# Message stage of a graph network: one-hots in one VectorE instruction, weights moved onto the messages by GpSimd

## The edit

- VectorE builds the one-hots of all 16 items of a half in one `tensor_tensor` (128 x 2048, `is_equal`). They are plain ones and zeros, with no weight. Both inputs, `iota_col` and `dl_tab`, are in SBUF.
- GpSimd multiplies the message by its edge weight after the SiLU (`weigh`: one `tensor_tensor` of 128 x 2048 and a copy of 16 weights into the last column, in place of the column of ones). TensorE waits for this.
- The shift of 6 of the 16 items moves to GpSimd, with the row read from an SBUF copy of it; VectorE keeps 10.
- VectorE scales and shifts half q+2 in the round of half q, for which it was half q+1.
- The two memsets of the column of ones are gone, and two semaphores of the batch norm block are one.

```diff
-        BY_VECTOR = 8
+        BY_VECTOR = 10
...
-        def build(eng, q, u):
-            col = q * HALF + u
-            return eng.tensor_scalar(onehot[:, q % 2 * HALF + u, :], iota_col[:], dl_tab[:, col:col + 1],
-                                     weight_tab[:, col:col + 1], ALU.is_equal, ALU.mult)
+        def weights_of(q):
+            return weight_tab[:, q * HALF:(q + 1) * HALF]
...
             @block.gpsimd
             def _(pool):
+                def shift(q):
+                    pool.wait_ge(s_scaled, q + 1)
+                    m = msg[q % MSGS][:, BY_VECTOR:HALF, 0:F]
+                    nc.gpsimd.tensor_tensor(m, m, over_w(z_shift_sb, HALF - BY_VECTOR), ALU.add).then_inc(s_pool_bn, 1)
+
+                def weigh(q):
+                    pool.wait_ge(s_msg, q + 1)
+                    m = msg[q % MSGS]
+                    nc.gpsimd.tensor_tensor(m[:, :, 0:F], m[:, :, 0:F], over_f(weights_of(q), HALF), ALU.mult)
+                    nc.gpsimd.tensor_copy(m[:, :, F], weights_of(q)).then_inc(s_weighted, 1)
+
+                shift(0)
+                shift(1)
                 for q in range(HALVES):
-                    if q >= 2:
-                        pool.wait_ge(s_prod, items0 + (q - 1) * HALF)
-                    for u in range(BY_VECTOR, HALF):
-                        last = build(nc.gpsimd, q, u)
-                    last.then_inc(s_pool_onehot, 1)
+                    weigh(q)
+                    if q + 2 < HALVES:
+                        shift(q + 2)
...
                 def shift(q):
                     dve.wait_ge(s_scaled, q + 1)
-                    m = msg[q % MSGS][:, :, 0:F]
-                    nc.vector.tensor_tensor(m, m, over_w(z_shift, HALF), ALU.add).then_inc(s_bn, 1)
+                    m = msg[q % MSGS][:, 0:BY_VECTOR, 0:F]
+                    nc.vector.tensor_tensor(m, m, over_w(z_shift, BY_VECTOR), ALU.add).then_inc(s_bn, 1)
...
                     if q >= 2:
                         dve.wait_ge(s_prod, items0 + (q - 1) * HALF)
-                    for u in range(BY_VECTOR // 2):
-                        build(nc.vector, q, u)
-                    if q + 1 < HALVES and q >= 1:
-                        scale(q + 1)
-                    for u in range(BY_VECTOR // 2, BY_VECTOR):
-                        last = build(nc.vector, q, u)
-                    last.then_inc(s_onehot, 1)
-                    if q + 1 < HALVES and q >= 1:
-                        shift(q + 1)
+                    nc.vector.tensor_tensor(onehot[:, q % 2 * HALF:(q % 2 + 1) * HALF, :], over_w(iota_col[:], HALF),
+                                            over_f(dl_tab[:, q * HALF:(q + 1) * HALF], HALF), ALU.is_equal).then_inc(s_onehot, 1)
+                    if q + 2 < HALVES:
+                        scale(q + 2)
+                        shift(q + 2)
...
                     act.wait_ge(s_bn, q + 1)
+                    act.wait_ge(s_pool_bn, q + 1)
...
-                    pe.wait_ge(s_msg, q + 1)
+                    pe.wait_ge(s_weighted, q + 1)
                     pe.wait_ge(s_onehot, oh0 + q + 1)
...
-                        if u == BY_VECTOR:
-                            pe.wait_ge(s_pool_onehot, q + 1)
```

More of the change, by code:

```diff
@@ L1603, in _ @@
                 act.wait_ge(s_dl, 16 * HALVES)
-        s_v, s_root, s_wide, s_silu, s_exp, s_sums = (sem(n) for n in ("bn_steps", "bn_root", "bn_wide", "bn_silu", "bn_exp", "bn_sums"))
+        s_v, s_root, s_wide, s_exp, s_sums = (sem(n) for n in ("bn_steps", "bn_root", "bn_wide", "bn_silu_and_exp", "bn_sums"))
         mean, var, scale_r, shift_r = (rows[:, k, :] for k in (RT0, RT1, RT2, RT3))
@@ L1635, in _ @@
                 step(nc.vector.tensor_scalar(score_tab, score_tab, wide[:, 0, F:SCW], wide[:, 1, F:SCW], ALU.mult, ALU.add))
-                for b in (ring, zbuf.rearrange("p h u f -> p (h u) f")):
-                    nc.vector.memset(b[:, :, F:SCW], 1.0)
-                dve.wait_ge(s_exp, 1)
+                dve.wait_ge(s_exp, 2)
                 step(nc.vector.scalar_tensor_tensor(weight_tab[:], score_tab, HUGE, weight_tab[:], ALU.min, ALU.mult))
@@ L1647, in _ @@
                 act.wait_ge(s_v, 16)
-                nc.scalar.activation(score_tab, score_tab, ACT.Silu).then_inc(s_silu, 1)
-                act.wait_ge(s_silu, 1)
+                nc.scalar.activation(score_tab, score_tab, ACT.Silu).then_inc(s_exp, 1)
+                act.wait_ge(s_exp, 1)
                 nc.scalar.activation(score_tab, score_tab, ACT.Exp).then_inc(s_exp, 1)
@@ L1666, in gnn_kernel @@
         s_z, stored = s_zout, 16 * (HALVES // 2)
-        s_scaled, s_bn, s_msg, s_pool_onehot, s_read = (sem(n) for n in (
-            "msg_scaled", "msg_bn", "msg_ready", "msg_pool_onehot", "msg_group_read"))
+        s_scaled, s_bn, s_pool_bn, s_msg, s_weighted, s_read = (sem(n) for n in (
+            "msg_scaled", "msg_bn", "msg_pool_bn", "msg_silu", "msg_weighted", "msg_group_read"))
         no = 5
@@ L1674, in gnn_kernel @@
         MSGS = len(msg)
-        BY_VECTOR = 8
+        BY_VECTOR = 10
         GW = M_GROUP * SCW
         z_scale, z_shift = bank[7][:, 0:F], bank[7][:, SCW:SCW + F]
+        z_shift_sb = wide[:, 1, 0:F]
         group_sums, all_sums = psum[:, 0:M_BANKS, 0:GW], psum[:, :, 0:GW]
```

## What the kernel has to compute

```python
exp_e = jnp.exp(_silu(_bn(hihj @ Wf + bf, f_gamma, f_beta)))
we = weight[src] * exp_e
sum_w_exp = jax.ops.segment_sum(we, dst, num_segments=N)
a = we / sum_w_exp[dst]
z = jnp.einsum('ed,hdk->ehk', hihj, Wg) + bg
z = _silu(_bn(z, g_gamma, g_beta))
msg = (a[:, :, None] * z).reshape(E, -1)
h = jax.ops.segment_sum(msg, dst, num_segments=N)
out = _bn(h, n_gamma, n_beta) + x
```

## Baseline

| | before |
|---|---|
| time, median of 3 runs | 12969.89 us (12963.03 to 12983.18) |
| the profiled execution: span | 12952.1 us |
| busy over the span: PE, DVE, ACT, POOL | 4921.0, 3468.1, 3218.0, 8422.9 us |
| 12300 to 12500 us (message stage): PE, DVE, ACT, POOL busy | 171.90, 200.00, 132.55, 198.39 us |
| granted TensorE clock in that stretch | 1.00 |

### Its profile

One profiled execution on the slowest core, in us unless ns is written; L12 is line 12 of the kernel. 1 busy time (PEld: TensorE's weight loads), 2 busy tenths in 40 slices (PEclk: granted clock), 3 DMA queues, 4 the chain that ended last, 5 costly groups with the idle time before them and its releaser, 6 DMA issues. The chain is left out here.

```text
span 12952.1 us, 95253 instructions
## 1 busy us (share of the span) xinstructions
PE 4921.0 (38%) x19461; PEld 2917.6 (23%) x19461; DVE 3468.1 (27%) x8112; ACT 3218.0 (25%) x7260; POOL 8422.9 (65%) x8885
## 2 busy tenths in 40 slices
PE   1222222342222233333334533334354333333587
PEld 0000000120000001111111323323343233333466
DVE  4000000110000112000000311111235666566799
ACT  3233333332323333223333300000012000001265
POOL 5666666556666664666666566666655666666698
PEclk5555555565555555555555555555566555555699
DMA  3222222222222222222222111111114444444444
GB/s 99 68 69 68 70 67 69 61 80 68 68 70 68 69 68 84 69 69 70 69 69 69 54 46 46 46 47 46 46 40 119 136 136 136 133 138 142 134 162 136
DMA packets 676226, 1070.51 MB, mean 83 GB/s; under 512 B 150819, under 2 KB 518699, under 8 KB 648827
## 3 DMA queue, kind: packets, MB, share of 16 engines
q0 software_dynamic: 329072, 676.05, 19.9%
q10 hardware_dynamic: 247712, 225.10, 5.4%
q1 hardware_dynamic: 98955, 163.50, 3.8%
HBM read 904.63 MB, written 161.05 MB: 82 GB/s over the span
## 5 line engine op out<-in xcount | busy, mean ns | idle before, releaser
L436 POOL DMA_INDIRECT big<-table_parts,tile_cols x4689 | 4462.6, 952 | 2469.2 <-issue 1407.4
L576 PE MATMUL psum<-big 128*128 x4992 | 2087.9, 479 | 4367.4 <-issue 3996.3
L436 POOL DMA_INDIRECT big<-ptable,tile_cols x1563 | 1518.8, 972 | 838.0 <-issue 465.9
L436 POOL DMA_INDIRECT big<-table,tile_cols x1563 | 1486.8, 951 | 737.4 <-issue 462.4
L576 PEld LDWEIGHTS psum<-big 128*128 128x128 bf16 x4992 | 515.6, 103 | 5639.2 <-issue 5639.2
L534 ACT ACTIVATE big<-big,ones 128x2048 bf16<-128x2048 bf16 x312 | 624.4, 2001 | 4672.7 <-PE psum L576 2337.1
L527 ACT ACTIVATE big<-iota_col,dl_tab 128x128 bf16<-128x128 f32 x4992 | 1491.0, 386 | 32.7 <-PEq L694 12.0
L1575 PE MATMUL psum<-acc,big 128*128 x3328 | 891.6, 437 | 1480.5 <-issue 886.9
L644 PE MATMUL psum<-big 128*128 x3328 | 852.8, 393 | 1378.0 <-issue 1294.8
L556 DVE TENSOR_REDUCE acc<-psum 128x128 f32<-128x384 f32 (+1 forms) x196 | 109.7, 560 | 4270.3 <-PE psum L579 1379.1
L1575 PEld LDWEIGHTS psum<-acc,big 128*128 128x128 f32 x3328 | 730.2, 309 | 1641.7 <-issue 1631.4
(11 more groups left out here) (296 smaller groups left out, 4175.7 us busy)
## 6 DMA issues: line engine op xcount, KB each, us to landing
big<-dl_rows ACTq DMA_DIRECT2D x104, 1024.0 KB
zrows<-big ACTq DMA_DIRECT2D x104, 1024.0 KB
big<-zrows SPq DMA_DIRECT2D x104, 1024.0 KB
big<-table_parts,tile_cols POOLq DMA_INDIRECT x4689
table_parts<-big SPq DMA_DIRECT2D x42, 672.0 KB, 3.5
big<-table,tile_cols POOLq DMA_INDIRECT x1563
big<-ptable,tile_cols POOLq DMA_INDIRECT x1563
ptable<-big SPq DMA_DIRECT2D x14, 455.0 KB, 4.0
```

The costliest lines, as they stand in the source:

```text
L436: pool.indirect_dma_start(out=slots[:, t % (groups * GT), 0:width], out_offset=None, in_=tab, in_offset=bass.IndirectOffsetOnAxis(ap=idx_t ...
L576: last = nc.tensor.matmul(held, m, rows_t, start=False, stop=False, skip_group_check=True)
```

## Measured

Change in run time: +0.77%.

The changed kernel took 13067.61 us (median of 4 runs, 13057.34 to 13071.13), the kernel before 12966.46 us (median of 4 runs, 12954.92 to 12983.18). The ratio is 1.0077, 95% interval 1.0063 to 1.0091: slower by 101 us.

What follows compares the result with a forecast made beforehand. VectorE's one-hots and GpSimd's work were taken to run in turn: 5.5 + 2.28 + 0.3 us, 8.1 us a half against 6.43; 104 times 1.67 us (174) plus 5 us on 12970 gave about 13147 us, range 13085 to 13230.

Steps and rivals of the forecast that it cites:

- Both engines were full before: Message stage of the kernel before: VectorE busy 200.00 and GpSimd 198.39 of 200 us, about 6.43 us a half.
- The one-hots and GpSimd's work come one after the other, and the scale and shift don't: Message stage: the one-hots, both inputs in SBUF, exclude GpSimd's work; scale and shift, one input in PSUM, overlap it.
- The length of a half: Message stage: GpSimd's 5.5 us, one-hots' 2.28 us and 0.3 us make 8.1 us, against 6.43 us before.
- the weighing: GpSimd's multiply in each half of the message stage, put at 3.86 us, 2048/896 of an earlier GpSimd instruction.
- GpSimd's shift: GpSimd's shift in each half of the message stage, put at 1.52 us, 768/896 of an earlier instruction.
- The one-hots: VectorE's one-hot instruction in each half of the message stage, put at about 2.28 us, added to GpSimd's time.
- handovers: Handovers and semaphores between the engines in each half of the message stage, put at 0.3 us.
- The first weighing: Start of the message stage: the first weighing adds about 5 us before TensorE can start.
- the other side: Message stage: the engines don't block each other; about 6.15 us a half, 12946 us; no chance of its own given.

## Afterwards

### Why the prediction was right and where it was wrong

The main cause of the measured outcome is that VectorE and GpSimd exclude each other. The new one-hot instruction of VectorE reads both its inputs, the node column and the table of destinations, from SBUF; while it runs, GpSimd's instructions stand, and while one of them runs, it stands. The weighing is GpSimd's multiply of a half of the messages by the edge weights. GpSimd's own 5.4 us a half and the one-hots' 2 us add up to 7.41 us, where a half had taken 6.44 us, and 104 halves make about the measured 101 us (12966.46 to 13067.61 us). In the trace the stage itself grew by 96 us, from 693.4 to 789.5. With only the node column moved to PSUM, so that the one-hot instruction has one SBUF input, the kernel took 12936.57 us, 26 us less than the kernel before (12962.73 us beside it). With the scale's row moved from PSUM to SBUF as well, and the node column left in SBUF, it took 13280.09 us. The operand's place decides, and not GpSimd's weighing or VectorE's instruction by itself.

- **Both engines were full before.** The prediction took this from 200.00 and 198.39 us busy of 200. It held: a half was 6.44 us in the timeline, and both engines showed hardly any idle time in it. Busy time can hold standing, but little of it here: GpSimd's one-hots took 783 ns at the least and 818 ns on average, and eight times the difference is 0.3 us a half, an estimate of the most that it stood.
- **The one-hots and GpSimd's work come one after the other, and the scale and shift don't.** This was the core of the forecast, read from an earlier stage, where the same VectorE instruction took 2.29 us beside GpSimd and 1.03 us alone. It held in this stage: the one-hots show 3.6 us with both inputs in SBUF and 2.29 us with one in PSUM; the scale, with one input in PSUM, took 2.28 us beside a running GpSimd, and 5.70 us once its row came from SBUF. The reading from the earlier stage was cruder than it looked: beside the same three GpSimd instructions VectorE also ran casts, one of which took 2.23 us instead of 0.87, so the 1.77 us that the three took too long were not the tensor_tensor's alone. The Trainium skill, "SBUF — State Buffer", section "Who interferes with whom", says that a VectorE instruction with at most one SBUF input, outside the modes that use both ports, doesn't contend with GpSimd, and one with two does against a GpSimd instruction that reads SBUF; all three kernels agree, with these numbers.
- **The length of a half was forecast as 8.1 us and was 7.41 us: this step missed.** It put the time at 13147 us and the range from 13085 us, above the measured 13067.61 us. Four terms of the sum, each against start-to-start distances: the weighing was put at 3.86 us, scaled up from a GpSimd multiply of 896 columns (1.69 us), and takes 3.56 us from its start to the next instruction's without interference (3.62 us long); from 1.69 us for 896 columns and 3.62 us for 2048 I estimate that 0.2 us of either does not grow with size. GpSimd's shift (the batch norm's shift added to 6 of 16 items) was put at 1.52 us and takes 1.65 us. The one-hots were put at 2.28 us and add 2.05 us to the weighing (5.61 against 3.56 us). And 0.3 us were put for handovers, and none show beside those 2.05 us, which would hold them; the traces don't split the two. Each engine's next instruction is already waiting when the other's ends, and the sum closes with 1.65 + 3.56 + 2.05 + 0.15 (the copy of the weights) = 7.41 us. The deviations -0.30, +0.13, -0.23 and -0.30 make the 0.70 us, 73 us in 104 halves, nearly all of the 79 us by which the forecast was too high. The start and the time of the kernel before make most of the rest. (The forecast's own sum, 12970 and 179, gives 13149 us, not 13147.)
- **The first weighing was to hold TensorE back by 5 us and cost 2.3 us.** From the first scaling to TensorE's first product it was 11.5 us before (12194.69 to 12206.15) and 13.7 us after (12214.72 to 12228.45). The first weighing came before TensorE as said, but before the change TensorE had waited for the first one-hots instead.
- **The price of the other side was close.** Without exclusion a half was put at 6.15 us and the time at 12946 us; the kernel with the node column in PSUM ran at 6.3 us a half on average and took 12936.57 us, 26 us less than before where 24 us less had been said. So the rest of the change is a small gain, which this one operand turned into a loss.

The Trainium skill, "Perfetto Trace Analysis", in its section on the GPSIMD instruction, advises to time GpSimd by the distance from start to start and not by the reported length; here the reported 5.67 us of a weighing fits the distance to the next start (5.61 us), but 2.05 us of it are standing, which neither shows.

### What to carry to other kernels

Before work is balanced between VectorE and GpSimd, count how many inputs each VectorE instruction reads from SBUF: with two, and GpSimd instructions that read SBUF beside it, its time adds to GpSimd's and the two must be budgeted as one, here 5.4 + 2.05 us; with one of them in PSUM, they overlap. A small constant operand that is read in every round is a cheap thing to move into a spare piece of PSUM: one copy of 128 columns was worth 127 us here (a loss of 101 us turned into a gain of 26), and the instruction was no slower for it (2289 ns, and 2292 ns undisturbed from SBUF). When an instruction is much longer than one of the same size elsewhere in the trace, look at what the other engine did at that moment, and subtract before scaling durations.

### What the runs showed of the hardware that was not expected

- The time in which an instruction stands for the other engine counts as busy time. The changed kernel's VectorE shows 197.07 us busy of 200, but its own work is 2.28 + 2.28 + 1.49 = 6.05 us of a 7.41 us half, 82%. The views of waits show none of this standing.
- The two engines' instructions came in the same turns in every round: GpSimd's shift, the one-hots, the weighing, and with the scale row in SBUF also the scale and the copy. The instruction that already waited went next, ahead of the other engine's following one, though that was queued. So GpSimd's copy of 16 weights went from 0.21 to 2.27 us behind a scale that had asked first.
- GpSimd's rate depends much on form and size. In the kernel before, its compare and multiply with two per-partition scalars took 817 ns for 128 columns, 6.4 ns a column; the tensor_tensor multiply with a broadcast weight took 3617 ns for 2048, 1.8 ns a column, with the node column in PSUM. The two differ in size too, so how much is the form's is not shown.
- TensorE's granted clock in the stage fell with the pace of the halves: 1.00 before, 0.89 in the changed kernel, 0.79 with the scale row in SBUF, and 0.99 with the node column in PSUM. These are means between the full 2.4 GHz and the lower 1.2 GHz; TensorE had less work between the same marks (1150 matmul records in 200 us before, 1010 in the changed kernel). It did not set the pace of the changed kernel: GpSimd stood idle before its weighings for 1.5 us in all 104 halves, and its instructions with the one-hots fill the half.
